# Gated units of a mixture stage: down products one whole group behind, three hidden buffers, shared tokens copied by DMA

### Which function is being tuned?

```python
def _swiglu(h, w1, w2, w3):
    return jax.nn.silu(h @ w1.T) * (h @ w3.T) @ w2.T
shared_out = _swiglu(x, sw1, sw2, sw3)
probs = jax.nn.sigmoid(jnp.clip(x @ router_w.T + routing_bias, -50.0, 50.0))
topk_probs, topk_idx = jax.lax.top_k(probs, 1)
for e in range(n_experts):
    y = _swiglu(xf, ew1[e], ew2[e], ew3[e])
    switched = switched + jnp.where(sel == e, p, 0.0)[:, None] * y
return 0.5 / total_weight * shared_out + switched / total_weight
```

### What does the change do?

Products down of a group all run in the step after its products up (lag 3), the transposes back one step later still (lag 4). `act`, `h`, `hh` and `hl` get three buffers, one for each piece. `hh` and `hl` of a piece are made one piece later. The weights' down part W2 is split in the step of lag 2, where it was lag 1. The shared unit copies its normalised tokens from the kept `r.xhat` in SBUF with a DMA, in place of computing them again on VectorE.

```diff
-        act_sb, h = sb("act", [P, 2, N4]), sb("h", [P, 2, N4])
-        hh, hl = sb("hh", [P, 2, N4], F32R), sb("hl", [P, 2, N4], F32R)
+        act_sb, h = sb("act", [P, IC, N4]), sb("h", [P, IC, N4])
+        hh, hl = sb("hh", [P, IC, N4], F32R), sb("hl", [P, IC, N4], F32R)
...
+        def before(i, r_, q):
+
+            for u, s in at(i, r_, 2 if q else 3):
+                yield u, s, (q - 1) % IC
...
         @block.sync
+                    else:
+                        sp.dma_start(f.xhat[:, s], r.xhat[:, bass.ds(u * GT, GT), :]).then_inc(x_loaded[s], 16)
+                if routed:
+                    for u, s in at(i, r_, 4):
                         wait(sp, o_kept, u + 1)
                         sp.dma_start(r.sorted_y[bass.ds(u * N4, N4), :].rearrange("(t p) d -> p t d", p=P),
                                      y_out[:, s]).then_inc(y_stored[s], 16)
...
         @block.gpsimd
                     for u, s in at(i, r_, 0):
 
-                        wait(pool, w_lo, 2 * u - 2)
+                        wait(pool, w13_lo, u - 1)
+                        wait(pool, w2_lo, u - 1)
                         pool.tensor_copy(row[:, s, :], r.weight_row[:, bass.ds(u, 1)]).then_inc(row_made, 1)
                         wait(pool, row_made, u + 1)
                     for q in range(IC):
-                        for u, s in at(i, r_, 2):
-                            n, z = u * IC + q, (s + q) % 2
+                        for u, s, p in before(i, r_, q):
+                            n = u * IC + p
                             wait(pool, hh_made, n + 1)
-                            wait(pool, used, n - 1)
-                            pool.tensor_tensor(hl[:, z, :], h[:, z, :], hh[:, z, :], ALU.subtract
+                            wait(pool, used, n - IC + 1)
+                            pool.tensor_tensor(hl[:, p, :], h[:, p, :], hh[:, p, :], ALU.subtract
                                                ).then_inc(hl_made, 1)
                         for u, s in at(i, r_, 0):
                             if q == 0:
                                 pool.indirect_dma_start(w[:, s, :], None, r.expert_w,
...
         @block.tensor
-                        if q >= 2:
-                            second(u, s, q - 2)
-                    if q < 2:
-                        for u, s in at(i, r_, 3):
-                            second(u, s, q + IC - 2)
+                    for u, s in at(i, r_, 3):
+
+                        if q == 0:
+                            wait(pe, y_kept, u - 1)
+                            wait(pe, w2_lo, u + 1 if routed else 1)
+                        wait(pe, hl_made, u * IC + q + 1)
+                        ws = s if routed else 0
+                        cols = slice(2 * IP + q * P, 2 * IP + q * P + P)
+                        products(pe, psY[:, s, :], wh[:, ws, cols], wl[:, ws, cols], hh[:, q, :], hl[:, q, :],
+                                 first=q == 0, last=q == IC - 1).then_inc(used, 1)
...
         @block.scalar
-                for u, s in at(i, r_, 1):
-                    if routed:
-                        wait(act, a_done, (u - 1) * IC)
-                        wait(act, w_loaded[s], (u - s) * 8 + 16)
-                        weights_hi(s, W13)
                 for q in range(IC):
                     for u, s in at(i, r_, 2):
...
+                        act.activation(act_sb[:, q, :], psA[:, z, :], ACT.Silu).then_inc(a_kept, 1)
+                    for u, s, p in before(i, r_, q):
+                        n = u * IC + p
                         wait(act, h_made, n + 1)
-                        wait(act, used, n - 1)
-                        act.activation(hh[:, z, :], h[:, z, :], ACT.Copy).then_inc(hh_made, 1)
-                    if q == 1:
-                        for u, s in at(i, r_, 3):
+                        wait(act, used, n - IC + 1)
+                        act.activation(hh[:, p, :], h[:, p, :], ACT.Copy).then_inc(hh_made, 1)
+                    if q == 0:
+                        for u, s in at(i, r_, 4):
                             wait(act, used, u * IC + IC)
                             wait(act, o_done, u - 1)
                             act.activation(yT[:, s, :], psY[:, s, :], ACT.Copy).then_inc(y_kept, 1)
                         for u, s in at(i, r_, 1):
+                            if routed:
+                                wait(act, w_loaded[s], (u - s) * 8 + 16)
+                                wait(act, a_done, (u - 1) * IC)
+                                act.activation(wh[:, s, W13], w[:, s, W13], ACT.Copy).then_inc(w13_hi, 1)
+                    if q == 1:
+                        for u, s in at(i, r_, 1):
                             wait(act, a_done, (u - 1) * IC)
                             f.scalar_hi(act, u, s)
-                            if routed:
-
+                        if routed:
+                            for u, s in at(i, r_, 2):
                                 wait(act, used, (u - 1) * IC)
-                                weights_hi(s, W2)
+                                act.activation(wh[:, s, W2], w[:, s, W2], ACT.Copy).then_inc(w2_hi, 1)
...
         @block.vector
-                        for u, s in at(i, r_, 0):
-                            f.vector_norm(dve, u, s)
+                    if q == 0 and routed:
+                        for u, s in at(i, r_, 1):
+                            wait(dve, w13_hi, u + 1)
+                            dve.tensor_tensor(wl[:, s, W13], w[:, s, W13], wh[:, s, W13], ALU.subtract
+                                              ).then_inc(w13_lo, 1)
                     if q == 1:
                         for u, s in at(i, r_, 1):
                             wait(dve, a_done, (u - 1) * IC)
                             f.vector_lo(dve, u, s)
-                            if routed:
-                                wait(dve, w_hi, 2 * u + 2)
-                                weights_lo(s, W2)
+                        if routed:
+                            for u, s in at(i, r_, 2):
+                                wait(dve, w2_hi, u + 1)
+                                dve.tensor_tensor(wl[:, s, W2], w[:, s, W2], wh[:, s, W2], ALU.subtract
+                                                  ).then_inc(w2_lo, 1)
-                for u, s in at(i, r_, 3):
+                for u, s in at(i, r_, 4):
                     wait(dve, o_done, u + 1)
```

More of the change, by code:

```diff
@@ L1442, in swiglu @@
         y_kept, o_done, o_kept = sem("y_kept"), sem("o_done"), sem("o_kept")
-        w_hi, w_lo = sem("w_hi"), sem("w_lo")
+        w13_hi, w13_lo, w2_hi, w2_lo = sem("w13_hi"), sem("w13_lo"), sem("w2_hi"), sem("w2_lo")
         W13, W2 = slice(0, 2 * IP), slice(2 * IP, 3 * IP)
         w_loaded = [sem(f"w_loaded{q}") for q in range(WS)]
+        x_loaded = [sem(f"x_loaded{q}") for q in range(2)]
         if routed:
@@ L1448, in swiglu @@
             row = sb("row", [P, 2, 1], I32)
-            x_loaded = [sem(f"x_loaded{q}") for q in range(2)]
             y_stored = [sem(f"y_stored{q}") for q in range(2)]
@@ L1455, in swiglu, with step @@
         at = steps_of(NG)
+        def before(i, r_, q):
+            for u, s in at(i, r_, 2 if q else 3):
+                yield u, s, (q - 1) % IC
         @block.sync
         def _(sp):
-            if routed:
-                def step(i, r_):
-                    for u, s in at(i, r_, 0):
-                        wait(sp, f.xT_done, u - 1)
+            if not routed:
+                sp.dma_start(w[:, 0, :], r.shared_w).then_inc(w_loaded[0], 16)
+            def step(i, r_):
+                for u, s in at(i, r_, 0):
+                    wait(sp, f.xT_done, u - 1)
+                    if routed:
                         sp.dma_start(f.xhat[:, s],
@@ L1469, in step @@
                                      y_out[:, s]).then_inc(y_stored[s], 16)
-                run_steps(sp, NG, 4, 2, step)
+            run_steps(sp, NG, 4, 2, step)
+            if routed:
                 for q in range(2):
                     sp.wait_ge(y_stored[q], 16 * (NG // 2))
-            else:
-                sp.dma_start(w[:, 0, :], r.shared_w).then_inc(w_loaded[0], 16)
         @block.gpsimd
@@ L1522, in step @@
                         if q == 0:
-                            wait(pe, w_lo, 2 * u + 1 if routed else 2)
+                            wait(pe, w13_lo, u + 1 if routed else 1)
                             wait(pe, f.lo_made, u + 1)
@@ L1533, in step @@
                         mm.then_inc(a_done, 1)
-                        if q >= 2:
-                            second(u, s, q - 2)
-                    if q < 2:
-                        for u, s in at(i, r_, 3):
-                            second(u, s, q + IC - 2)
+                    for u, s in at(i, r_, 3):
[7 more added lines that the diff above has]
+                                 first=q == 0, last=q == IC - 1).then_inc(used, 1)
                     if q == 1:
                         for u, s in at(i, r_, 1):
```

(55 more changed lines are left out.)

### Where does the old version spend its time?

One profiled execution on the slowest core, in us unless ns is written; L12 is line 12 of the kernel. 1 busy time (PEld: TensorE's weight loads), 2 busy tenths in 40 slices (PEclk: granted clock), 3 DMA queues, 4 the chain that ended last, 5 costly groups with the idle time before them and its releaser, 6 DMA issues. The chain is left out here.

```text
span 2821.7 us, 92544 instructions
## 1 busy us (share of the span) xinstructions
PE 2194.8 (78%) x33264; PEld 1652.5 (59%) x33264; DVE 1786.9 (63%) x3978; ACT 1380.1 (49%) x3710; POOL 1032.0 (37%) x1273
## 2 busy tenths in 40 slices
PE   3999847879999599997887533978830964899996
PEld 2777634557777477775555322756620534788885
DVE  4777646966676599895555442755533776566664
ACT  2666525755555344443443511546620781455553
POOL 2444303642222155555665045025565024222221
PEclk9999968999999799999999666999975555999998
DMA  4000000000000100000110201023421310000002
GB/s 110 23 22 21 17 5 1 0 11 17 15 15 13 26 1 0 0 0 20 28 27 19 82 32 37 0 64 118 126 64 38 94 53 0 6 1 0 0 0 61
DMA packets 154880, 82.34 MB, mean 29 GB/s; under 512 B 50890, under 2 KB 149126, under 8 KB 154758
## 3 DMA queue, kind: packets, MB, share of 16 engines
q1 hardware_dynamic: 137550, 54.40, 7.2%
q0 software_dynamic: 7456, 21.91, 2.5%
q10 hardware_dynamic: 9752, 4.42, 0.7%
HBM read 60.73 MB, written 19.93 MB: 29 GB/s over the span
## 5 line engine op out<-in xcount | busy, mean ns | idle before, releaser
L1245 POOL TENSOR_TENSOR L1f_hl<-L1f_h,L1f_hh 128x512 fp32r<-128x512 f32 x128 | 176.7, 1392 | 193.9 <-DVE L1f_hh L1257 187.9
L1222 ACT ACTIVATE L1f_h<-L1f_H,L1f_w_b 128x512 f32<-128x512 f32 x192 | 132.5, 690 | 149.6 <-PE L1f_H L790 132.6
L348 POOL TENSOR_TENSOR L3f_wide<-L3f_flat,head_of_row 128x512 f32<-128x512 f32 x64 | 66.7, 1042 | 288.3 <-ACT L3f_xhat L519 280.4
L1257 DVE CAST L1f_hh<-L1f_h 128x512 fp32r<-128x512 f32 x192 | 125.8, 668 | 31.1 <-ACT L1f_h L1222 24.2
L348 POOL TENSOR_TENSOR L1a_wide<-L1a_flat,head_of_row 128x512 f32<-128x512 f32 x64 | 66.7, 1042 | 214.9 <-ACT L1a_flat L512 214.9
L529 DVE TENSOR_REDUCE L1a_mx<-L1a_S 128x16 f32<-128x1024 f32 x64 | 78.4, 1225 | 78.7 <-PE L1a_S L393 78.7
L348 POOL TENSOR_TENSOR L0a_wide<-L0a_flat,head_of_row 128x512 f32<-128x512 f32 x64 | 66.7, 1042 | 153.0 <-ACT L0a_xhat L519 97.7
L1490 POOL TENSOR_TENSOR L2f_routed_hl<-L2f_routed_h,L2f_routed_hh 128x512 fp32r<-128x512 f32 x66 | 84.9, 1287 | 83.9 <-ACT L2f_routed_hh L1581 75.7
L529 DVE TENSOR_REDUCE L0a_mx<-L0a_S 128x16 f32<-128x1024 f32 x64 | 78.4, 1225 | 57.0 <-PE L0a_S L393 57.0
L1759 PE MATMUL L3a_X<-ident,L3a_xhat 128*128 128x128 f32 x64 | 30.5, 476 | 107.5 <-DVE L3a_xhat L1804 107.5
L1075 POOL TENSOR_TENSOR L0f_parts<-L0f_parts 128x256 f32<-128x256 f32 x64 | 53.6, 838 | 136.2 <-ACT L0f_parts L1052 136.0
(11 more groups left out here) (472 smaller groups left out, 7544.3 us busy)
## 6 DMA issues: line engine op xcount, KB each, us to landing
sorted_x<-L2f_gate_zero SPq DMA_DIRECT2D x22, 256.0 KB, 3.7
L2f_routed_xhat<-sorted_x SPq DMA_DIRECT2D x22, 256.0 KB, 2.7
sorted_y<-L2f_routed_y_out SPq DMA_DIRECT2D x22, 256.0 KB, 2.4
x_all<-x SPq DMA_DIRECT2D x8, 512.0 KB, 11.2
L0a_ctxT<-ctx_T SPq DMA_DIRECT2D x64, 64.0 KB, 1.8
L1a_ctxT<-ctx_T SPq DMA_DIRECT2D x64, 64.0 KB, 1.8
L2a_ctxT<-ctx_T SPq DMA_DIRECT2D x64, 64.0 KB, 1.8
L3a_ctxT<-ctx_T SPq DMA_DIRECT2D x64, 64.0 KB, 1.8
```

The costliest lines, as they stand in the source:

```text
L348: pool.tensor_tensor(wide[:, s], flat[:, s, :].rearrange("p (b n) -> p b n", b=B2).unsqueeze(2).broadcast_to([P, B2, 4, S]), c.head_of_row ...
L1222: act.activation(h[:, q % 3, :], psH[:, q % 2, :], ACT.Relu, bias=b1[:, q:q + 1]).then_inc(h_kept, 1)
L1245: pool.tensor_tensor(hl[:, q % 3, :], h[:, q % 3, :], hh[:, q % 3, :], ALU.subtract).then_inc(hl_pool, 1)
L1257: dve.tensor_copy(hh[:, q % 3, :], h[:, q % 3, :]).then_inc(hh_made, 1)
```

### What were the times without the change?

| what | value |
|---|---|
| median of three runs | 2825.94 us |
| profiled execution, its own time | 2823.42 us |
| its span | 2821.7 us |
| PE, DVE, ACT, POOL busy | 78%, 63%, 49%, 37% of the span |
| mean granted clock | 0.883 |
| shared unit, from its first transpose to its last sum | 1667.0 to 1866.7 us |
| routed unit, from its first transpose to its last matmul | 1869.7 to about 2078 us |

### Did it help?

New time over old: 1.0033, so close to no change.

The change is slower: a median of 2835.90 us in ten runs (2834.41 to 2839.80) against 2826.77 us for the kernel before (2824.55 to 2830.40), ratio 1.0033 with a 95% interval of 1.0023 to 1.0043. That is 9.1 us more, where 22 were forecast: the direction is right, the size is less than half.

What follows compares the result with a forecast made beforehand. No engine full in the routed unit; a loop through the weight load sets the pace, lengthened through W2. 2826 + 30 (routed) - 9 (shared) + 2 (drain) + 2 (copies) = 2851, rounded down to 2848 us, range 2826 to 2872.

Steps and rivals of the forecast that it cites:

- The loss of the routed unit: Routed unit: 1.8 us more in each of some 20 periods, 36 us slower, or 24 without the collision; taken as 30.
- The gain of the shared unit: Shared unit: about twelve undisturbed groups at 7.3 us for 8.0 give 9 us back.
- a longer drain and queued copies: 2 us lost to longer drain of both units; token copies queue among the shared unit's scatters, 0 to 10, counted as 2.
- a loop through the weight load: Routed unit before: weight load, ScalarE's wait, activation, high half and low half let the next load go; period 9.1 us.
- The new loop: Routed unit: W2 split mid-step, GpSimd waiting for it at the step's top, ahead of the load; about 10.3 us.
- the collision: Routed unit: output store and next token load, released by the same low half, fall into the weight load's flight; 0.6 us more.
- TensorE's own need for a group: Shared unit: without its gaps TensorE would need about 7.3 us a group, for 8.0.
- The strongest other side: Routed unit: no loop through W2, TensorE freed, 9.1 to 7.3 us for 20 groups, about 2785 us; chance of faster 0.12.

### Why the direction was right and the size wrong

**The main cause.** The change made the routed unit 25.1 us longer because it closed a longer loop around the weight load. The low half of W2 is now made in the middle of the same step whose start waits for it, behind the arrival of the previous weights; GpSimd stands at that wait (87.8 us in all) ahead of the next load. A period is 10.45 us for 9.12, times 19 is 25.3 us; outside these 19 periods the unit took 38.7 us before and 38.5 after. Against it stand 12.9 us that the shared unit gained, where TensorE was busy for the whole of 1760 to 1840 us and made 200 matmuls in 40 us for 175. With W2 split one slot earlier and all else as changed, the kernel took 2777.36 us, 0.9843 of the kernel before (2822.54 us beside it): same matmuls, same late high halves, same loads, and the routed unit fell from 237.0 to 185.3 us. That settles the cause of the loss: not the deeper pipeline, but the place of one split in it.

**The step of the forecast that failed.** The mechanism was right, and its terms were mis-sized. The loss of the routed unit was put at 30 us and measured 25.1. The gain of the shared unit was put at 9 us less 4 for a longer drain and queued copies, 5 in all, and measured 12.9; that is the larger error, 8 us of the 13 between the forecast's terms and the two traces. With only the shared unit as changed the kernel took 2811.38 us, 11.2 less than the kernel before, so this gain does not rest on one trace.

**"Before, a loop through the weight load sets the pace, 9.1 us."** Right: 19 loads at 9.12 us each, and ScalarE idle for the weights in 17 of some 20 steps, 7.4 us in all. Another limit lay close beneath it: in three steps late in the unit ScalarE did not wait for the weights at all, and the period was still 9.0 us.

**"The new loop goes through W2 and takes 10.3 us."** Right in its path. The 10.3 us were meant without the collision of the next paragraph, and the measured 10.45 holds it: the median weight load landed after 4.8 us, 0.4 later than before, which leaves about 10.05. Late in the unit the period is 10.2 to 10.3 us. In three periods it is 11.0 us, where the granted clock of TensorE was 0.84 to 0.85 of 2.4 GHz, that is, at times on its lower level of 1.2 GHz, after TensorE had stood idle 2.7 to 3.0 us in each of the five steps before. These rows go together; no run separates the clock from the rest, and most steps with the same idle time were at 1.00.

**"Store and token load fall into the weights' flight, 0.6 us more."** They do collide, but the price was counted too high. These are the landing times on the page before and on the page after (size, median us from issue to landing):

```profile
L2f_routed_xhat<-sorted_x SPq DMA_DIRECT2D x22, 256.0 KB, 2.7
sorted_y<-L2f_routed_y_out SPq DMA_DIRECT2D x22, 256.0 KB, 2.4
```

```profile
L2f_routed_xhat<-sorted_x SPq DMA_DIRECT2D x22, 256.0 KB, 3.9
sorted_y<-L2f_routed_y_out SPq DMA_DIRECT2D x22, 256.0 KB, 4.0
```

The two smaller transfers, for which no engine is seen to wait in 1885 to 2070 us, bore most of it, 1.2 and 1.6 us. The weights took 4.8 us in the median, for 4.4 before: 0.4. Loop and collision together made 10.9 us in the sum, 1.8 above before, and 1.5 for each of 20 periods was used, 30 us for the unit. It measured 1.33 in each of 19, and 25.1: 5 us too many.

**"The shared unit gives 9 us back."** The direction was right, but TensorE's own need for a group was put at 7.3 us, with no working; it is 7.0 (35 matmuls at 200 in 40 us), and TensorE was busy for all of these 40 us. The twelve groups behind the scatters gained 11.5 us (from the fourth transpose of tokens to the last, 96.7 us before and 85.2 after).

**"Less 2 us for the longer drain, and 2 us for copies queued among the scatters."** Neither showed, and these 4 us are the largest part of the error in the shared unit. From its last transpose of tokens to its end it was 16.3 us before and 16.1 after, although there is one more step. From its start to its fourth transpose under the scatters it was 94.4 us before and 93.1 after, with the DMA copies in it.

So the terms were 30 - 9 + 4 = 25, rounded down to 22; in the traces they are 25.1 - 12.9 = 12.2, and the medians give 9.1. A small difference of two larger terms carries the errors of both. Here the loss was 5 us too large, the gain of the shared unit 4 too small, and the 4 us taken off it were not there, all on the slow side. Why the medians differ by 3 us less than the units in the two traces stays open; single executions of one kernel differ by as much.

**The strongest other side, "if no loop closes through W2, TensorE is freed in the routed unit too, about 2785 us".** The loop did close, so it did not happen. With W2 split earlier, and no such loop, the time was 2777 us. That the two agree so well is in part luck: the routed unit gained 26.6 us where this sum has 36, since a period took 7.87 us and not 7.3, and the shared unit gave more than the sum's 5.

**A step of mine that failed in the experiments.** Taking one low half of 1.29 us out of the loop, by making it ahead of the wait for W2, was to gain 22 us and gained 4 to 6: the kernel took 2825.93 us, 1.0019 of the kernel before where the change took 1.0033. The way from row copy to load fell by only 1.04 us, and the median weight load, with the store now issued 0.4 to 1.1 us behind it and no longer 1.3 to 1.4, rose from 4.8 to 5.4 us. The period fell from 10.45 to 10.09 us. So the slower weight load took back 0.6 of the 1.04 us. That the store and the token load behind it made it slower fits every run, but no run moved them alone.

### What carries over to other kernels?

When work is moved a step later in a pipeline, look for who waits for it at the top of a step. A wait for something made in the middle of the same step can turn two independent chains into one loop, and its length, all operations and flights around it, is then the least that a period can be, however idle the engines are. Write the loop down from the timeline, both old and new; if it contains a DMA in flight, as here, it is the first thing to cut: a move of one split by one slot did it. And where the forecast is the difference of a loss and a gain, price the gain as carefully: an engine's full rate can be read from any stretch in which it is never idle.

### What did the runs show of the hardware?

GpSimd's low half takes 1.29 us, but in the run with the earlier W2 split it sometimes took 2.10 (timeline of that run):

```profile
1948.90 0.96 DVE L1626 TENSOR_TENSOR L2f_routed_wl<-L2f_routed_w,L2f_routed_wh 128x768 fp32r<-128x768 f32 x1 [0.61 <-ACT L2f_routed_wh L1590]
1948.91 2.10 POOL L1501 TENSOR_TENSOR L2f_routed_hl<-L2f_routed_h,L2f_routed_hh 128x512 fp32r<-128x512 f32 x1 [0.22 <-PE L2f_routed_Y L790]
```

VectorE began a subtraction of two SBUF operands 0.01 us before it, and GpSimd's operation is longer by nearly that subtraction (0.81 against 0.96 us). In the same run the row copy took 0.94 us in some steps and 0.18 in others; the one at 1940.69 began 0.07 us behind such a subtraction and ended with it. Its low halves averaged 1.40 us in 1875 to 2000 us where they averaged 1.28 in the change. This may be a part of why that run's period is 7.87 us and not 7.0; it was not tested by itself. The Trainium skill, page "SBUF — State Buffer", section "Who interferes with whom", says that a VectorE instruction with two SBUF inputs contends with a GpSimd instruction that reads SBUF, and that the ports they share are an exclusive lock for which the order of issue decides. The rows shown agree with it: VectorE began first and kept its 0.96 us, and GpSimd's 1.29 became 2.10.

How long the weight load is in flight depended on what followed it. It landed after 4.4 us in the median with the store about 4 us behind it (before), after 4.8 us with the store 1.3 to 1.4 us behind it (the change), and after 5.4 us with the store 0.4 to 1.1 us behind it (the low half made ahead of the wait for W2).
